# A graph network on one core: convolutions from the last edge group to the first, second results kept by edge, one gathered row set in the attention

## What was changed

Table rows become 3 x 68 floats: maximum (with the edge's row number in column 64), base, and a copy of `x`. Both convolutions walk the edge groups from the last to the first, with the scan reversed, so that the first edge of a target holds its maximum. The second convolution gathers `src` and `dst` rows of `T1` (8 indirect DMAs of 816-byte rows a group) into four buffers, computes the base `x + relu(h) @ root + bias` for both ends of every edge and stores it by edge (`B2`), stores the running maxima by edge too (`M2` in rows, `MT2` transposed), and scatters nothing; the node base goes to the output alone. The attention gathers rows of `M2` by the row number found in the `src` row, loads `B2` and `MT2`, and gets the maximum at `dst` by one more scan and four transposes a group. The cut rows for the scans are loaded group by group in place of one 6272 KB load. The zeroing of `T1` moves from SyncE to ScalarE's queue, and `T2` with its zeroing is gone. In both convolutions two reductions over the knots become three additions.

```diff
-        T1 = nc.dram_tensor("T1", (2 * N, C), F32, kind="Internal").ap()
-        T2 = nc.dram_tensor("T2", (2 * N, C), F32, kind="Internal").ap()
+        T1 = nc.dram_tensor("T1", (3 * N, U), F32, kind="Internal").ap()       # U = 68
+        M2 = nc.dram_tensor("M2", (TILES * P + 1, C), F32, kind="Internal").ap()
+        MT2 = nc.dram_tensor("MT2", (C, TILES * P), F32, kind="Internal").ap()
+        B2 = nc.dram_tensor("B2", (TILES * P, 2 * C), F32, kind="Internal").ap()
...
 # GpSimd, second convolution
+                    gather(n.slot(SLOTS), T1n, 0, ROW, t["gathered"])          # ROW = 3 * U
+                    gather(n.slot(SLOTS), T1n, 1, ROW, t["gathered"])
 # GpSimd, attention
-                    gather(n, at, T2n, 2 * C, 2)
+                    gather(n.parity, M2, 0, C, at["gathered"])
...
 # ScalarE, start
+            act.dma_start(T1z[0], zero[0:ZP, :].unsqueeze(1).broadcast_to([ZP, N // ZP, U])).then_inc(s_zero, 16)
...
 # TensorE, second convolution: both after product(g, 0) and product(g, 1)
+                def turn_ends(g):
+                    ...
+                    for j in range(TPG):
+                        tr = pe.transpose(bank[6][:, j * P:j * P + P],
+                                          (lnc, lnq)[g.parity][:, 2 * j:2 * j + 2, :].rearrange("p t c -> p (t c)"), ident[:, :])
+                def end_roots(g):
+                    ...
+                    for j in range(TPG):
+                        mm = pe.matmul(bank[7][:, j * P:j * P + P], ehT[:, j * P:j * P + P], root[1][:, :],
+                                       start=True, stop=True)
...
 # TensorE, attention, between the turning of the sums and the products of the next group
+                    for j in range(TPG):
+                        tr = pe.transpose(bank[1][:, j * C:j * C + C], full[e.parity][:, j * P:j * P + P],
+                                          ident[0:C, 0:C])
...
 # VectorE, convolutions
-                    V_.tensor_tensor_scan(agg[g.parity][:, :], restart[0:C, bass.ds(g.times(EG), EG)],
-                                          bank[4][0:C, :], agg[1 - g.parity][:, EG - 1:EG], ALU.add, ALU.max)\
+                    V_.tensor_tensor_scan(agg[g.parity][:, ::-1], ends_cut[g.parity][:, ::-1],
+                                          bank[4][0:C, ::-1], agg[1 - g.parity][:, 0:1], ALU.add, ALU.max)\
...
-                    V_.tensor_reduce(msg[:, tiles, :], V[:, tiles].rearrange("p j (k o) -> p j o k", o=C), AX, ALU.add)\
+                    V_.tensor_tensor(V[:, :, 0:2 * C], V[:, :, 0:2 * C], V[:, :, 2 * C:4 * C], ALU.add)\
...
+                    V_.tensor_tensor(V[:, :, 0:C], V[:, :, 0:C], V[:, :, C:2 * C], ALU.add)\
...
+                    V_.tensor_tensor(msg[:, :, :], V[:, :, 0:C], V[:, :, 4 * C:5 * C], ALU.add)\
...
 # VectorE, second convolution
+                def base_out(g):
+                    ...
+                    V_.tensor_tensor(o, r, rows[:, :, 2 * U:2 * U + C], ALU.add).then_inc(s["base"].sem, 1)
+                    wait(dve, s["base"], g, "acc")
+                    V_.tensor_tensor(o, o, bias[1][:, :].unsqueeze(1).broadcast_to([P, NPP, C]), ALU.add)\
...
 # VectorE, attention, before the values are weighed
+            def hold_full(g):
+                ...
+                V_.tensor_tensor_scan(full[g.parity][:, :], begins_cut[g.slot(SLOTS)][0:C, 0:EG], runs[g.parity][:, :],
+                                      full[1 - g.parity][:, EG - 1:EG], ALU.add, ALU.max).then_inc(at["full"].sem, 1)
```

More of the change, by code:

```diff
@@ L40 @@
 KO = K * C
-ARENA = 12800
+ARENA = 15200
+U = 68
+ROW = 3 * U
+SLOTS = 4
 RESTART = -(2.0 ** 127)
@@ L171, in build @@
         DT = sb("DT", [P, MG * MT // 2, P])
-        restart = sb("restart", [P, TILES * P + 2], BF16)
+        ends_cut = [sb(f"ends_cut{i}", [C, EG], BF16) for i in (0, 1)]
+        begins_cut = [sb(f"begins_cut{i}", [P, EG + 2], BF16) for i in range(SLOTS)]
         arena = sb("arena", [P, ARENA])
@@ L248, in build @@
         x1 = [att_mem.take([P, 2 * TPG, C]) for _ in (0, 1)]
+        b2 = [att_mem.take([P, TPG, 2 * C]) for _ in (0, 1)]
+        runs = [att_mem.take([C, EG]) for _ in (0, 1)]
+        full = [att_mem.take([C, EG]) for _ in (0, 1)]
         xn = att_mem.take([P, TPG, 2 * C])
@@ L446, in _ @@
             scatter_done(sp, s)
-            node_stores_done(sp, s, 16)
+            stores_done(sp, s["nstore"])
+            stores_done(sp, s["xstore"])
             def step2(g):
+                if (g - 2).within(G):
+                    n = g - 2
+                    wait(sp, t["row"], n)
+                    sp.sem_inc(sp_gate, 1)
+                    sp.dma_start(M2[bass.ds(n.from_end(G, EG, 1), EG)].rearrange("(t p) c -> p t c", p=P),
+                                 srow[n.parity][:, :, 0:C]).then_inc(t["mstore"][n.parity], 16)
+                if (g - 1).within(G):
+                    n = g - 1
+                    wait(sp, t["out"], n, "out")
+                    sp.sem_inc(sp_gate, 1)
+                    rows, p = node_rows(out, n)
+                    sp.dma_start(rows, no[n.parity][0:p, :, 0:C]).then_inc(t["nstore"][n.parity], 16)
                 if (g + 1).within(G):
@@ L466, in step2 @@
-                    rows, p = node_rows(out, n)
-                    sp.dma_start(rows, no[n.parity][0:p]).then_inc(t["nstore"][n.parity], 16)
-            each(sp, step2, 1, 1)
+                    sp.dma_start(MT2[:, bass.ds(n.from_end(G, EG), EG)], agg[n.parity]).then_inc(t["tstore"][n.parity], 16)
+                if (g + 1).within(G):
+                    load_ends(t, g + 1)
+                if g.within(G):
+                    wait(sp, t["base"], g, "out")
+                    sp.sem_inc(sp_gate, 1)
+                    sp.dma_start(B2[bass.ds(g.from_end(G, EG), EG)].rearrange("(t p) c -> p t c", p=P),
+                                 be[g.parity]).then_inc(t["bstore"][g.parity], 16)
@@ new lines, in _, with step3 @@
+            each(sp, step2, 1, 2)
+            for name in ("mstore", "tstore", "bstore"):
+                stores_done(sp, t[name])
+            def step3(g):
+                if (g + 2).within(G):
+                    n = g + 2
+                    wait(sp, at["full"], n - 2)
+                    sp.sem_inc(sp_gate, 1)
+                    sp.dma_start(runs[n.parity][:, :], MT2[:, bass.ds(n.times(EG), EG)]).then_inc(at["rload"][n.parity], 16)
+                    wait(sp, at["s1"], n - SLOTS, "max")
+                    sp.sem_inc(sp_gate, 1)
+                    sp.dma_start(begins_cut[n.slot(SLOTS)][:, :],
+                                 begins_d[bass.ds(n.times(EG), EG + 2)].rearrange("(a e) -> a e", a=1).broadcast_to([P, EG + 2]))\
+                        .then_inc(at["cut"][n.slot(SLOTS)], 16)
+                if (g + 1).within(G):
+                    n = g + 1
+                    wait(sp, at["x1"], n - 2, "dst")
+                    sp.sem_inc(sp_gate, 1)
+                    sp.dma_start(b2[n.parity], B2[bass.ds(n.times(EG), EG)].rearrange("(t p) c -> p t c", p=P))\
+                        .then_inc(at["bload"][n.parity], 16)
@@ L494, in _, with gather, scatter @@
                 pool.dma_start(Wv[C:P, q, :], a["L1_gnn_W3"]).then_inc(s_w, 16)
-            half_bound = pool.to_reg(2 * N - 1)
+            third_bound = pool.to_reg(3 * N - 1)
             out_bound = pool.to_reg(N - 1)
[L498 to L507, removed]
+            def gather(slot, table, k, width, done):
+                for j in range(TPG):
+                    pool.indirect_dma_start(
+                        out=gath[slot][:, j, k, 0:width], out_offset=None, in_=table,
+                        in_offset=bass.IndirectOffsetOnAxis(gidx[slot][:, k * TPG + j:k * TPG + j + 1], 0),
+                    ).then_inc(done[slot], 16)
+            def scatter(g, s, table, bound, width):
                 for j in range(TPG):
@@ L511, in scatter @@
                         out_offset=bass.IndirectOffsetOnAxis(sidx[g.parity][:, j:j + 1], 0),
-                        in_=srow[g.parity][:, j, :], in_offset=None, bounds_check=bound, oob_is_err=False,
+                        in_=srow[g.parity][:, j, 0:width], in_offset=None, bounds_check=bound, oob_is_err=False,
                     ).then_inc(s["scattered"][g.parity], 16)
[L515 to L539, removed]
+            s = cs[1]
             def step(g):
@@ L543, in step @@
                     n = g + 3
-                    wait(pool, at["gidx"], n, "dst")
+                    wait(pool, s["gidx"], n)
+                    wait(pool, s["ecen"], n - 2)
+                    pool.sem_inc(pool_gate, 1)
+                    gather(n.parity, a["x"], 0, C, s["gathered"])
+                if (g - 1).within(G):
+                    n = g - 1
+                    if n.h is None and n.off == 0:
+                        pool.wait_ge(s_zero, 16)
+                    wait(pool, s["sidx"], n)
+                    wait(pool, s["rowid"], n)
+                    wait(pool, s["row"], n)
```

(102 more changed lines are left out.)

352 lines of the change are left out of this document (216 added, 136 removed).

## The program it belongs to

```python
def spline_conv(x, src, dst, pseudo, W, root, bias):        # 5 x 5 knots, 4 of them per edge
    xk = einsum('ni,kio->nko', x, W)
    msg = sum over the 4 knots of basis * xk[src, knot]
    agg = segment_max(msg, dst)                              # 0 where a node has no edge
    return agg + x @ root + bias

h = maximum(layernorm(x), 0)
x = x + spline_conv(relu(spline_conv(h, ..., W1, root1, bias1)), ..., W2, root2, bias2)
h = maximum(layernorm(x), 0)
d = gelu(layer_norm(gelu(layer_norm(coords @ Wd1 + bd1)) @ Wd2 + bd2))
logits = (h @ W1)[dst] - (h @ W2)[src] + d
a = softmax of logits over the edges of one dst, by feature
return x + segment_sum(a * ((h @ W3)[src] + d), dst)
```

## Where the time went without the edit

| what | value |
|---|---|
| median of 3 runs | 2475.33 us |
| the profiled execution | 2496.36 us, its span 2494.6 us |
| busy share of the span | PE 65%, PEld 45%, DVE 68%, ACT 25%, POOL 57% |
| chain that ended last | PE 24%, another core or an unknown queue 17%, DVE 12%, issue 10%, ACT 3% |
| the same by line, the largest | PE L826 13% |
| DMA | 184.35 MB, mean 74 GB/s |

### Its profile

One profiled execution on the slowest core, in us unless ns is written; L12 is line 12 of the kernel. 1 busy time (PEld: TensorE's weight loads), 2 busy tenths in 40 slices (PEclk: granted clock), 3 DMA queues, 4 the chain that ended last, 5 costly groups with the idle time before them and its releaser, 6 DMA issues.

```text
span 2494.6 us, 31094 instructions
## 1 busy us (share of the span) xinstructions
PE 1626.4 (65%) x6961; PEld 1116.2 (45%) x6961; DVE 1706.4 (68%) x3357; ACT 631.9 (25%) x1544; POOL 1430.5 (57%) x1400
## 2 busy tenths in 40 slices
PE   4877777787788888887877877544444443444342
PEld 1465555565555666565655555322222222322221
DVE  4688677787778776666656666666666766666674
ACT  2542222222223322222212222412221222121221
POOL 3036455565556556565655555676666766766673
PEclk7689899998989899999989998666665666666676
DMA  6723232232223234443433433111111111111110
GB/s 186 158 56 81 51 79 68 66 75 67 69 68 80 76 111 132 122 122 113 128 110 110 128 112 93 40 36 30 35 35 32 38 32 34 36 34 34 33 38 10
DMA packets 277849, 184.35 MB, mean 74 GB/s; under 512 B 229079, under 2 KB 238764, under 8 KB 277685
## 3 DMA queue, kind: packets, MB, share of 16 engines
q1 hardware_dynamic: 232036, 122.59, 18.0%
q0 software_dynamic: 44768, 61.28, 9.8%
q10 hardware_dynamic: 1008, 0.08, 0.0%
HBM read 104.60 MB, written 83.32 MB: 75 GB/s over the span
## 4 chain that ended last, share of the span: by engine, by line
PE 24%; another core or an unknown queue 17%; DVE 12%; issue 10%; ACT 3%; DVEq 1%; POOL 0%; DMA 0%; ACTq 0%; POOLq 0%
PE bank L826 13%; PE bank L815 3%; DVE msg L1124 2%; PE bank L913 2%; DVE arena L1316 2%; PE bank L860 2%; DVE arena L1345 2%; PE bank L840 1%; DVE arena L1323 1%; PE bank L849 1%; PE bank L903 1%; PE bank L783 1%; ACT arena L732 1%; DVEq L96 1%
## 5 line engine op out<-in xcount | busy, mean ns | idle before, releaser
L826 PE MATMUL bank<-Wk,arena 128*128 128x320 f32 x2352 | 771.5, 467 | 99.2 <-ACT arena L645 43.8
L502 POOL DMA_INDIRECT gath<-T,gidx x588 | 604.2, 1027 | 300.4 <-issue 180.5
L509 POOL DMA_INDIRECT T<-srow,sidx x392 | 410.9, 1048 | 479.0 <-issue 468.4
L826 PEld LDWEIGHTS bank<-Wk,arena 128*128 128x128 f32 x2352 | 445.3, 203 | 260.4 <-issue 110.7
L1115 DVE TENSOR_TENSOR arena<-bank,A 128x320 f32<-128x320 f32 x392 | 190.1, 485 | 377.6 <-PE bank L826 182.8
L645 ACT ACTIVATE arena<-bank 128x384 f32<-128x384 f32 x392 | 187.8, 489 | 685.8 <-PE bank L815 371.7
L502 POOL DMA_INDIRECT gath<-in_x_dram,gidx x196 | 200.4, 1022 | 182.5 <-ACT gidx L576 122.8
L509 POOL DMA_INDIRECT out_dram<-srow,sidx x196 | 201.1, 1026 | 86.1 <-issue 56.4
L1124 DVE TENSOR_REDUCE msg<-arena 128x128 f32<-128x640 f32 x196 | 243.2, 1241 | 1.7
L893 PE MATMUL bank<-ident,arena 128*128 128x128 f32 x196 | 54.5, 433 | 273.0 <-issue 178.4
L913 PE MATMUL bank<-arena,Wqk 128*128 128x512 f32 x98 | 81.0, 921 | 226.1 <-ACT arena L742 194.3
(11 more groups left out here) (154 smaller groups left out, 2462.3 us busy)
## 6 DMA issues: line engine op xcount, KB each, us to landing
arena<-in_x_dram SPq DMA_DIRECT2D x96, 256.0 KB
T<-arena SPq DMA_DIRECT2D x96, 256.0 KB
arena<-T SPq DMA_DIRECT2D x48, 512.0 KB
T<-zero SPq DMA_DIRECT2D x1, 12500.0 KB, 102.1
T<-zero SPq DMA_DIRECT2D x48, 256.0 KB
out_dram<-arena SPq DMA_DIRECT2D x48, 256.0 KB
gath<-T,gidx POOLq DMA_INDIRECT x588
restart<-restart_d SPq DMA_DIRECT2D x1, 6272.0 KB, 19.1
```

What stands on the lines that cost most here:

```text
L502: pool.indirect_dma_start(out=gath[g.parity][:, j, k, 0:width], out_offset=None, in_=table, in_offset=bass.IndirectOffsetOnAxis(gidx[g.par ...
L509: pool.indirect_dma_start(out=table, out_offset=bass.IndirectOffsetOnAxis(sidx[g.parity][:, j:j + 1], 0), in_=srow[g.parity][:, j, :], in_ ...
L826: mm = pe.matmul(bank[2 + j % 2][:, 0:KO], ZT[j % 2][:, c, :], Wk[n - 1][:, c].rearrange("p k o -> p (k o)"), start=(c == 0), stop=(c == K ...
```

## Timing with the edit

New time over old: 1.058, so slower.

The kernel after took 2627.9 us, the median of 10 runs (2619.73 to 2643.9), beside 2483.14 us of the kernel before (10 runs): a ratio of 1.058, 95% interval 1.054 to 1.062. It is slower by 5.8%. The profiled execution of after has a span of 2624.1 us, that of before 2494.6 us: 129.5 us more.

The account below looks back on a forecast made before the run. It took TensorE as nearest to full in the second convolution and chained groups, no full engine, in the attention. 80 + 64 - 25 = 119 us slower, rounded down for overlap to 105, gave 2580 us, range 2470 to 2690.

Parts of the forecast that it names:

- one of the predicted terms: Second convolution: four more turns and four more root products a group on TensorE, 64 us slower after overlap.
- the three terms: Attention 80 us slower, second convolution 64 us slower, first convolution 25 us faster: 119 us slower in sum.
- the discount for overlap: Second convolution: part of the added 0.63 and 1.16 us a group fills TensorE's waits for messages; 1.3 us remain.
- a term with the wrong sign: Attention: four saved gathers a group off the path, added scan and turns on it; 1.6 us a group, 80 us slower.
- the unnamed wait of ScalarE: Attention: 305 us over 40 groups, tied to TensorE's low clock; busier groups halve it, giving 2395 us; faster had chance 0.2.
- The first convolution: wrong sign: First convolution: VectorE's loss of nearly 1 us a group is partly on the path, 25 us faster.
- The start-up, counted as even: Start-up: zeroing starts earlier but meets the first loads, so no change in time.

## Review

### Why the total was near and its terms were not

The prediction said slower, 2580 us in a range of 2470 to 2690; the kernel took 2627.9 us. The direction held, and the work added to the second convolution is the main cause, as one of the predicted terms had it. But of the three terms one was too small by two thirds and two had the wrong sign, and the errors cancelled: the attention came out 235 us better than forecast, the rest together some 245 us worse. That the total came near was luck.

**The main cause: TensorE's work for the edge ends in the second convolution.** The prediction priced four more turns and four more root products at 1.8 us a group, took off what would fill TensorE's waits, and got 1.3 us a group, 64 us. The stage went from 13.83 to 17.71 us a group, 186 us in 48 steps. With the turns and products of the ends and ScalarE's evacuation between them left out of the changed kernel (VectorE's additions and all bytes kept), the stage took 14.30 us a group, against 16.6 to 16.8 us in kernels with this work on the same chip: 2.4 us a group, 114 us in all. The whole kernel then took 2443.4 us where the old kernel took 2440.0 us beside it.

The step that failed is the discount for overlap. The rows of the added work are 1.05 us (products) and 0.60 us (turns) a group, so it cost more than its own rows. It did fill TensorE's waits for messages, as forecast (39.5 us over the stage without it, 8.4 us with it), but it brought a wait of its own: TensorE stood idle ahead of the root products of the nodes for 92.5 us with it and 38.4 us without, mostly until ScalarE had evacuated (copied out of their accumulator bank) the turns of the nodes (84.5 and 25.1 us). The granted clock over the stage was 0.94 before and 0.87 after; in the runs of this comparison it was 0.89 with the work and 0.91 without. The rest of the 3.9 us a group was not taken apart: 14.30 us is 0.5 to 0.8 us above the 13.5 to 13.8 us of three traces of the old stage, and about 1 us lies between traces of the changed stage itself (17.71 us when the result was measured, 16.6 to 16.8 us when the work was left out beside it).

**The attention: a term with the wrong sign.** The prediction held that the gathers saved are off the path, since GpSimd was busy 138 of 200 us and no wait was for a gather, and counted 80 us of added work. The added work was sized well: 1.33 us a group by leaving it out, against 1.6 us. The failed step is the reading of GpSimd's share. Its twelve indirect DMAs a group take 1.04 us each and 0.30 us between, 16 us, more than the 13.5 us in which the rest of a group can be done; a share of 69% was taken over groups that were 13.5 and 23.0 us long in turn, and the short ones could not follow each other at that rate. From 1931 us on, 14 long groups show how: in each, ScalarE is released 2.2 to 2.6 us after the last of 24 indirect DMAs issued in a row, which take 32 us, and GpSimd then pauses for 4.0 to 4.9 us until ScalarE has copied the next indices. Stream and pause together are the 36.6 us of a short and a long group. With four of the twelve left out of the old kernel and nothing else changed, all groups took about 13.7 us and the kernel 2241.9 us beside 2462.4 us, 220 us less; with the new kernel's single accumulator bank alone, nothing changed (2462.9 us). So the change gains about 4.4 us a group from the gathers and pays 1.3 us. The prediction named the unnamed wait of ScalarE as its strongest way to the other side, and that wait did vanish, but it put it down to TensorE's low clock, which busier groups would lift; without the added work the wait stayed away too.

**The first convolution: wrong sign.** The prediction counted 25 us less, for two reductions of 1.24 us replaced by three shorter additions. VectorE did get less to do, and the stage took 54 us more. With the reductions put back alone its step fell from 14.8 to 13.9 us, 44 us, and the granted clock there rose from 0.89 to 0.94. The step that failed is taking VectorE's busy time for the path: half of the old reductions ran before the last weighing, all of the additions run behind it. That this order is what costs was not tested, and TensorE did not wait longer for the messages (55 us with the additions, 62 us with the reductions); its own rows took longer, 571 us in 718 us against 534 us in 676 us. The Trainium skill ("VectorE: DVE Perf Modes", "Rules for kernel authors") says of a `tensor_reduce` on the hot path that one should consider restructuring it; VectorE's busy time agrees (495 us with the additions, 533 us with the reductions), the time of the stage does not.

**Not foreseen: 44 us between the convolutions.** ScalarE now waits for the last scatters ahead of its part of the small network. Moving that wait behind it brought the first read of gathered rows 36 us forward, and the first node result only about 13 us: VectorE then got one product of TensorE 22.7 us after the end of its row. The kernel with the wait moved took 1.049 times the time of before (1.043 to 1.054), against 1.058 (1.054 to 1.062) without the move, from earlier runs, so a gain in the total is not shown. In both kernels the late results of TensorE fall into a stream of 32 gathers that GpSimd issues in 40 us to fill the four buffers (eight at first in the old kernel), and in both the longest wait ends within 3 us of the stream's end. That makes the stream the likely cause of most of the 44 us, but no run was made without it.

The start-up, counted as even, took 8 us more.

### What to carry to other kernels

Compare an engine's work per group, issue gaps included, with the length of the shortest group, not its busy share with the mean: an engine at 69% can forbid the pace that all others could keep. Price a change by stage, and look for what each stage would take without it; a total that comes out right can rest on terms that don't. Work added to the engine that a stage waits on most should be counted in full, with the waits that a hop to another engine and back brings, and a saving on another engine in that stage only when it shortens the last wait.

### What the hardware showed that was not expected

TensorE's rows can end well before those who wait for them are released: 8.6 us in the long groups of the attention before, 22.7 us in the first group of the second convolution with the wait moved. The profile calls such waits "remote" because no row ends near the release. In the attention they go with GpSimd's stream of indirect DMAs: with twelve a group there were 360 us of them on ScalarE between 1620 and 2460 us, with eight none. They also end with a stream: in 14 long groups of the attention before 2.2 to 2.6 us after the row of its last DMA, and in the second convolution after, where eight gathers a group go out in a row, all 26 of ScalarE's "remote" waits of over 6 us ahead of its evacuations end between 1.1 us before and 2.0 us after that point. The number of DMAs does not decide it alone: the second convolution has eight indirect DMAs a group before and after, and 131 us of such waits ahead of these evacuations before, 255 us after, and 143 us after with TensorE's work for the ends left out. So the added work and the streams may cost more together than either alone; no run shows the work without the streams, nor by which way they make TensorE late.

TensorE's granted clock goes between its two levels, 2.4 and 1.2 GHz, within each group of the attention that the timelines show, before and after: it falls in a pause of TensorE and comes back once its rows have resumed (before, 1.00 from 2017.0 to 2020.0 us, at work, and 0.50 from 2034.0 to 2039.0 us, in the pause of the long group; after, 1.00 from 2106 to 2110 us and 0.50 from 2114 to 2118 us, when its rows start again behind a pause of 6.6 us). Its mean there rose only from 0.66 to 0.73. The Trainium skill ("TensorE: Matmul & The Clock Gate", "HAM oscillation — how this bites in real kernels") describes a kernel whose clock falls in each wait for a DMA. The trace agrees that the clock falls in each pause; but the kernel before with one gathered set still had a mean of 0.75, and its even short groups show that it was not the falling clock alone that made the long ones.
